# First-norm statistics on ScalarE, residual rows on TensorE, and a new order around the last heads of a decoder layer

**Profiler page.** One profiled execution on the slowest core, in us unless ns is written; L12 is line 12 of the kernel. 1 busy time (PEld: TensorE's weight loads), 2 busy tenths in 40 slices (PEclk: granted clock), 3 DMA queues, 4 the chain that ended last, 5 costly groups with the idle time before them and its releaser, 6 DMA issues.

```text
span 1476.2 us, 32470 instructions
## 1 busy us (share of the span) xinstructions
PE 1311.0 (89%) x9538; PEld 890.4 (60%) x9539; DVE 946.7 (64%) x2514; ACT 702.5 (48%) x1307; POOL 688.1 (47%) x1231
## 2 busy tenths in 40 slices
PE   5688979889799798897989699998999999999993
PEld 3235545445454454554535376667888888888882
DVE  4888868778686786886853464445555555655551
ACT  2464765645656556466563466663233223223320
POOL 4271552724616337146251347762555455555541
PEclk8699999999999899999999899999999999999997
DMA  4000130300302103002050448762223322322334
GB/s 153 30 1 29 35 110 2 115 29 1 125 18 93 50 1 115 29 21 94 1 172 14 176 140 161 197 149 72 43 50 46 46 47 45 50 43 50 46 46 129
DMA packets 61782, 102.31 MB, mean 69 GB/s; under 512 B 7712, under 2 KB 51182, under 8 KB 59198
## 3 DMA queue, kind: packets, MB, share of 16 engines
q1 hardware_dynamic: 44685, 80.99, 18.2%
q0 software_dynamic: 17024, 20.53, 9.1%
HBM read 74.30 MB, written 31.60 MB: 72 GB/s over the span
## 4 chain that ended last, share of the span: by engine, by line
PE 64%; DVE 13%; issue 8%; POOL 7%; ACT 4%; DMA 1%; DVEq 0%; SPq 0%; POOLq 0%; ACTq 0%
PE ps L1911 14%; PE ps L1897 14%; PE ps L1658 6%; PE ps L1823 5%; PE ps L1808 5%; PE ps L1572 4%; PE ps L1647 4%; PE ps L1618 3%; DVE ps L659 3%; POOL weights_region L1357 2%; POOL weights_region L1336 2%; PE ps L1600 2%; DVE work_region L659 1%; PE ps L1560 1%; PE ps L1885 1%
## 5 line engine op out<-in xcount | busy, mean ns | idle before, releaser
L1276 ACT ACTIVATE work_region<-ps,bup 128x256 f32<-128x256 f32 x312 | 131.1, 471 | 312.2 <-PE ps L1897 307.0
L659 DVE CUSTOM_DVE_ANT_0 ps<-ps,work_region 128x512 f32<-128x512 f32 (+3 forms) x512 | 234.5, 523 | 18.1 <-PE ps L1572 16.0
L1911 PE MATMUL ps<-weights_region,work_region 128*128 x1872 | 218.8, 273 | 5.3 <-issue 1.0
L1897 PE MATMUL ps<-work_region,weights_region 128*128 128x256 f16 x1872 | 213.6, 275 | 1.1 <-DVE work_region L1005 1.1
L1357 POOL TENSOR_SCALAR_AFFINE_SELECT weights_region<-weights_region 128x128 f32<-128x128 f32 x512 | 149.6, 322 | 117.5 <-ACT weights_region L1099 114.5
L1099 ACT ACTIVATE weights_region<-ps 128x512 f32<-128x512 f32 (+1 forms) x256 | 167.1, 703 | 75.0 <-PE ps L1600 73.9
L1911 PEld LDWEIGHTS ps<-weights_region,work_region 128*128 128x128 f16 x1872 | 177.0, 98 | 38.3 <-issue 17.3
L1897 PEld LDWEIGHTS ps<-work_region,weights_region 128*128 x1872 | 184.5, 99 | 23.9 <-issue 1.3
L1491 POOL DMA_INDIRECT res_dram<-work_region,g_dest x78 | 135.0, 1730 | 80.8 <-DVE work_region L1027 62.9
L1572 PE MATMUL ps<-weights_region 128*128 128x512 f16 (+3 forms) x512 | 112.4, 313 | 19.3 <-DVE work_region L659 17.6
L1647 PE MATMUL ps<-work_region,weights_region 128*128 128x512 f32 x256 | 119.4, 607 | 4.2 <-ACT work_region L1105 4.2
(11 more groups left out here) (174 smaller groups left out, 2096.6 us busy)
## 6 DMA issues: line engine op xcount, KB each, us to landing
work_region<-in_x SPq DMA_DIRECT2D x16, 512.0 KB, 4.0
weights_region<-in_ctx SPq DMA_DIRECT2D x8, 1024.0 KB, 6.9
weights_region<-in_ctxT SPq DMA_DIRECT2D x8, 1024.0 KB, 9.0
work_region<-in_wu SPq DMA_DIRECT2D x8, 1024.0 KB
work_region<-in_wd SPq DMA_DIRECT2D x8, 1024.0 KB, 8.1
work_region<-in_xT SPq DMA_DIRECT2D x8, 512.0 KB, 4.3
x_dram<-work_region SPq DMA_DIRECT2D x8, 512.0 KB, 3.5
xh_dram<-work_region SPq DMA_DIRECT2D x8, 512.0 KB, 3.2
```

The lines of the kernel that those rows point to most:

```text
L659: ins = nc.vector.tensor_tensor_reduce(ps[:, 3 + r, c:c + w], ps[:, 3 + r, c:c + w], mask[:, T - w:T], 1.0, -BIG, ALU.add, ALU.max, mx[:, ...
L1897: ins = nc.tensor.matmul(ps[:, f // 2, (f % 2) * MB:(f % 2 + 1) * MB], weights[:, 0, w, bass.ds(e, 1), c:c + P].rearrange("p o n -> p (o n)"),
L1911: ins = nc.tensor.matmul(ps[:, 4 + u, i * C:(i + 1) * C], a[:, f, i * P:(i + 1) * P], weights[:, 1, w, bass.ds(e, 1), f * C:(f + 1) * C].r ...
```

**Timings so far.**

- median of three runs: 1475.21 us (1474.15 to 1475.26)
- the profiled execution, its own time: 1477.97 us
- its span: 1476.2 us
- busy in the span: PE, DVE, ACT, POOL: 1311.0, 946.7, 702.5, 688.1 us
- chain that ended last: PE, DVE, issue, POOL, ACT: 64, 13, 8, 7, 4%
- one middle batch, from one `take` of the first four heads to the next: 98.65 us

**Computes.**

```python
x = x + attn(layernorm(x), W_kqv, W_proj, q_norm_w, k_norm_w)
#   k, q, v = split(layernorm(x) @ W_kqv.T); q, k = rms_norm(rope(q)), rms_norm(rope(k))
#   softmax(causal(q @ k.T / sqrt(16))) @ v, then @ W_proj.T
x = x + xattn(layernorm(x), ctx, ctx, ctx)
#   (gelu(xn @ ctx.T) * (xn @ ctx.T)) @ ctx
x = x + ffn(layernorm(x), gate_w, gate_bias, Wu, bu, Wd, bd, sWu, sbu, sWd, sbd)
#   sum over the 2 best of 8 experts of share * (gelu(xn @ Wu.T + bu) @ Wd.T + bd), + 0.1 * shared
```

**Modification.**

- The first norm's sums leave VectorE (`norm1`) and become ScalarE activations with an accumulated output, for batch `b + 2` during `finish(b)`; GpSimd makes mean and root from them there. `x_in` is loaded apart from `xT`.
- The residual rows enter the projection's bank by a product with the identity (`rows_in`) ahead of the projection; VectorE's `residual1` is gone, statistics and norm read PSUM, and ScalarE copies the sum to `res`. All of `tr2` goes through bank 4.
- Rope of tile 2 (`rope_sin`, `rope_add`) stands behind GpSimd's last selects, `xh_low` two heads earlier; on ScalarE the roots of tiles 0 to 2 come a head earlier, `aug_high(0)` at head 13, the root of tile 3 ahead of `v_out`.
- `qk` of tile 3 stands at head 14, `values` of group 2 at head 13, the second `tr3` pair at heads 12 and 14 with a second bank, `v` of tiles 2 and 3 behind the projection.
- QT of tiles 0 and 2 is copied by ScalarE.
- One middle batch leaves the loop and is written out.

```diff
-        PROJ_BANK = (0, 1, 2, 0)
-        TR2_BANK = (4, 1, 2, 0)
+        PROJ_BANK = (0, 1, 2, 3)
+        TR2_BANK = 4
...
 # VectorE
-            def residual1(b, i):
-                if i == 0:
-                    dve.wait_ge(res_loaded, at(b, 16, 16))
+            def moments2(b, i):
                 dve.wait_ge(proj_done, at(b, NT, i + 1))
-                nc.vector.tensor_tensor(res[:, i, :], res[:, i, :], ps[:, PROJ_BANK[i], 0:C], ALU.add).then_inc(x1_ready, 1)
-                dve.wait_ge(x1_ready, at(b, NT, i + 1))
-                moments(res, i, "norm", norm_step, b, NORM, var_ready)
+                link(nc.vector.bn_stats(stats[:, i, :], ps[:, PROJ_BANK[i], 0:C]), "norm", norm_step, b, NORM)
+                dve.sem_inc(passed, 1)
+                nc.vector.bn_aggr(mv[:, i, :], stats[:, i, :]).then_inc(var_ready, 1)
...
                 if before is not None:
                     norm3(before, 2)
+                    norm3(before, 3)
                 divide(b, 0)
-                if before is not None:
-                    norm3(before, 3)
                 if more:
-                    norm1(n)
                     rope_in(n, 0)
                     rope_in(n, 1)
                 take(b, 1)
                 divide(b, 1)
                 if more:
                     rope_in(n, 2)
-                    rope_inverse(n, 0)
-                    rope_norm(n, 0)
+                    for i in range(2):
+                        rope_inverse(n, i)
+                        rope_norm(n, i)
                 take(b, 2)
                 divide(b, 2)
                 if more:
-                    rope_inverse(n, 1)
-                    rope_norm(n, 1)
                     aug_low(n, 0)
-                    rope_inverse(n, 2)
-                    rope_norm(n, 2)
-                    aug_low(n, 1)
                 if before is not None:
                     router(before)
+                if more:
+                    rope_in(n, 3)
+                    aug_low(n, 1)
                 take(b, 3)
                 divide(b, 3)
                 if more:
-                    query_T(n, 0)
+                    rope_inverse(n, 2)
+                    rope_norm(n, 2)
...
                 if more:
-                    rope_in(n, 3)
                     query_T(n, 1)
                     aug_low(n, 2)
+                    rope_inverse(n, 3)
+                    rope_norm(n, 3)
                 for f in range(NF):
                     activate(b, f, act)
                     if more:
-                        if f == 0:
-                            rope_inverse(n, 3)
-                            rope_norm(n, 3)
                         if f == 1:
-                            query_T(n, 2)
                             aug_low(n, 3)
...
 # ScalarE
+            def total1(b, i):
+                sc.wait_ge(x_loaded, at(b, 16, 16))
+                nc.scalar.activation(xn[:, i, :], x_in[:, i, :], ACT.Identity, accum_out=sum1[:, i:i + 1]).then_inc(sum1_ready, 1)
+
+            def spread1(b):
+                sc.wait_ge(mean1_ready, at(b, 1, 1))
+                for i in range(NT):
+                    nc.scalar.activation(xn[:, i, :], x_in[:, i, :], ACT.Square, bias=mean1[:, i:i + 1], scale=1.0 / 16,
+                                         accum_out=var1[:, 0, i:i + 1]).then_inc(sq1_ready, 1)
...
             def norm2_T(b, i):
                 sc.wait_ge(tr2_done, at(b, NT, i + 1))
                 nc.scalar.copy(x2T[:, :, i * P:(i + 1) * P],
-                               ps[:, TR2_BANK[i], 0:C].rearrange("p (k t) -> p k t", k=KC)).then_inc(x2T_ready, 1)
+                               ps[:, TR2_BANK, 0:C].rearrange("p (k t) -> p k t", k=KC)).then_inc(x2T_ready, 1)
+                nc.scalar.copy(res[:, i, :], ps[:, PROJ_BANK[i], 0:C]).then_inc(x1_ready, 1)
...
-                        if h == 13:
+                        if h == 12:
                             for i in range(3):
                                 rope_root(n, i)
-                        if h in (14, 15):
-                            aug_high(n, h - 14)
+                        if h == 13:
+                            aug_high(n, 0)
                 if more:
                     qk_out(n, 3)
+                    aug_high(n, 1)
+                    rope_root(n, 3)
                     v_out(n, 0, b)
                     key_T(n, 0)
+                    query_T(n, 0)
                     aug_high(n, 2)
...
                 if more:
                     key_T(n, 1)
-                    rope_root(n, 3)
                 for f in range(NF):
...
                         if f == 1:
                             aug_high(n, 3)
                             key_T(n, 2)
+                            query_T(n, 2)
                         if f == 3:
                             key_T(n, 3)
+                        if f >= 4 and stats:
+                            total1(b + 2, f - 4)
+                if stats:
+                    spread1(b + 2)
+                    sc.wait_ge(sq1_ready, at(b + 2, NT, NT))
...
 # GpSimd
                 for h in range(CUT, H):
                     causal(b, h)
+                    if more and h in (9, 11):
+                        rope_sin(n, (h - 9) // 2)
                     if before is not None:
                         if h == 8:
                             root3(before, 3)
-                        if h in (10, 11):
-                            xh_low(before, h - 8)
-                    if more:
-                        if h == 9:
-                            root1(n)
-                            rope_sin(n, 0)
-                        if h == 10:
-                            rope_add(n, 0)
-                        if h == 11:
-                            rope_sin(n, 1)
-                        if h == 12:
-                            rope_add(n, 1)
-                            rope_sin(n, 2)
-                        if h == 13:
-                            rope_add(n, 2)
+                        if h in (9, 10):
+                            xh_low(before, h - 7)
+                    if more and h in (10, 11):
+                        rope_add(n, h - 10)
                 if more:
+                    rope_sin(n, 2)
+                    rope_add(n, 2)
                     rope_sin(n, 3)
+                    rope_add(n, 3)
...
 # TensorE
+            def rows_in(b, i):
+                if i == 0:
+                    pe.wait_ge(res_loaded, at(b, 16, 16))
+                nc.tensor.matmul(ps[:, PROJ_BANK[i], 0:C], ident[:], res[:, i, :], start=True, stop=False)
...
             def tr2(b, i):
                 pe.wait_ge(xn2_ready, at(b, NT, i + 1))
+                if i >= 1:
+                    pe.wait_ge(x2T_ready, at(b, NT, i))
...
-                    if before is not None and h in (12, 13):
-                        tr3(before, h - 10, b)
-                    if more:
-                        if h in (8, 9, 11, 15):
-                            i = (8, 9, 11, 15).index(h)
-                            qk(n, i, b, before)
-                        if h in (12, 13):
-                            v(n, h - 12, b)
-                    if h == 14:
-                        values(b, 2, before)
-                        if before is not None:
-                            gate(before, n if more else None)
+                    if more and h in (8, 9, 11):
+                        qk(n, (8, 9, 11).index(h), b, before)
+                    if before is not None and h in (12, 14):
+                        tr3(before, h // 2 - 4, b, n if more else None)
+                    if h == 13:
+                        if more:
+                            v(n, 0, b)
+                            v(n, 1, b)
+                        values(b, 2)
+                    if more and h == 14:
+                        qk(n, 3, b)
+                    if before is not None and h == 15:
+                        gate(before)
                 values(b, NG - 1)
                 if more:
+                    pe.wait_ge(cos_ready, at(n, NT, NT))
+                for i in range(NT):
+                    rows_in(b, i)
+                if more:
                     augT(n, 0, b, before)
-                    v(n, 2, b)
                 for i in range(NT):
                     project(b, i)
                 if more:
+                    v(n, 2, b)
                     v(n, 3, b)
```

More of the change, by code:

```diff
@@ L423, in batch @@
                     if g == 0 and first:
-                        load_next(0)
+                        next_x(0)
+                        next_xT(0)
+                    if g == 2 and more:
+                        next_x(b + 1)
                     if g == 2 and last:
@@ L557, in link @@
                 dve.wait_ge(signal, at(b, per, steps[kind]))
[L559 to L584, removed]
+            FRONT, NORM, DIVIDE = NT * 2, NT, NG * 2
             def rope_in(b, i):
@@ L738, in begin, with finish @@
                 take(b, 0)
-            def finish(b, more, before):
```

(79 more changed lines are left out.)

65 lines of the change are left out of this document (35 added, 30 removed).

**Forecast.** Fixed-order chains on GpSimd, ScalarE and VectorE end four stretches per batch where no engine is full; 3.5 + 1 + 1 + 1.5 = 7 us, seven batches 49 us, less 4: 1475 - 45 = 1430 us, 8 in 10 between 1408 and 1454.

**Outcome.** Change in run time: -3.0%.

The changed kernel took 1430.51 us (median of 4 runs, 1430.01 to 1433.84) against 1474.68 us before (4 runs, 1468.67 to 1475.26): a ratio of 0.9703, with a 95% interval of 0.9676 to 0.973. It is 44 us faster, and the forecast of 1430 us holds.

A forecast was written before the change was run, and what follows sets the result against it.

The forecast's parts named there:

- Heads and the wait for the last selects: First stretch, from head 8: most of TensorE's 2.25 and 3.14 us waits for GpSimd should go; 3.5 us per batch won.
- Last values to the projection: Second stretch: the clock may hold if the wait shrinks, but four residual products add TensorE work; 1 us won.
- Second norm: Third stretch: four 0.42 us residual adds leave VectorE's chain, against one transpose bank and four more ScalarE copies; 1 us won.
- Hidden rows: Fourth stretch: tile 3's root and inverse leave the chain, ScalarE's copy of tile 2's queries gives some back; 1.5 us won.
- The statistics on ScalarE: First norm's statistics, moved to ScalarE: claimed to fall where ScalarE waits; no size given.
- the ends: Outside the seven batches that carry a next one: some 4 us lost, taken off the 49 us.

**Why the prediction was right.**

**The main cause is GpSimd's order.** The forecast was 1430 us, the change measured 1430.51 us against 1474.68 us before. What it named first, work in GpSimd's order that holds the causal selects, is what the whole gain hangs on: with the first norm's statistics and root put back in their old places, and tile 2's rope put back between the selects, but all other parts of the change kept, the kernel took 1476.17 us, 0.9993 of the time before. Put back one at a time, the rope cost 21.4 us and the statistics 21.6 us: they stand in one chain and add. In the kernel before, moving tile 2's rope alone won 14.3 us (1461.09 us); the statistics alone were not tried there, and putting them back also brings VectorE's own work for them and the old loads of `x`. That GpSimd passes their delay on to the selects is read from its timeline, which in the kernel before, in a middle batch from head 9 on (start, duration, instruction, count, idle before it and what ended that), shows that chain:

```profile
372.34 2.01 POOL L1299 TENSOR_TENSOR work_region<-work_region 128x4 f32<-128x4 f32 x2 [2.80 <-DVE work_region L584]
374.30 1.69 POOL L1336 TENSOR_TENSOR weights_region<-weights_region,work_region 128x128 f32<-128x128 f32 x4
375.95 1.21 POOL L1357 TENSOR_SCALAR_AFFINE_SELECT weights_region<-weights_region 128x128 f32<-128x128 f32 x4
...
383.24 1.29 POOL L1343 TENSOR_TENSOR weights_region<-weights_region 128x512 f32<-128x512 f32 x1
384.47 1.72 POOL L1336 TENSOR_TENSOR weights_region<-weights_region,work_region 128x128 f32<-128x128 f32 x4
386.12 1.54 POOL L1357 TENSOR_SCALAR_AFFINE_SELECT weights_region<-weights_region 128x128 f32<-128x128 f32 x4
387.63 1.27 POOL L1343 TENSOR_TENSOR weights_region<-weights_region 128x512 f32<-128x512 f32 x1
388.86 3.04 POOL L1357 TENSOR_SCALAR_AFFINE_SELECT weights_region<-weights_region 128x128 f32<-128x128 f32 x8
```

From 372.34 to 391.90 us GpSimd has no gap. The root (2.01 us, after 2.80 us of standing for VectorE's statistics) and tile 2's rope (1.72 + 1.27 us) lie in it, and TensorE's last values start at 392.03 us, right behind it. What the two cost is not their own time alone: behind the wait TensorE's last values ran at a clock of 0.58 to 0.64 in six batches with the rope put back, and at 1.00 in all seven of the changed kernel. Over the seven batches, the rope put back alone cost 15.5 us in the wait and 6.0 us in the values behind it, the statistics 12.2 us in heads and wait and 6.9 us in the values. The kernel after, in the same part of its own batch:

```profile
455.44 2.91 POOL L1392 TENSOR_SCALAR_AFFINE_SELECT weights_region<-weights_region 128x128 f32<-128x128 f32 x8
458.63 1.49 POOL L1392 TENSOR_SCALAR_AFFINE_SELECT weights_region<-weights_region 128x128 f32<-128x128 f32 x4 [0.29 <-ACT weights_region L1095]
460.30 0.54 POOL L1392 TENSOR_SCALAR_AFFINE_SELECT weights_region<-weights_region 128x128 f32<-128x128 f32 x2 [0.18 <-ACT weights_region L1095]
461.00 0.54 POOL L1392 TENSOR_SCALAR_AFFINE_SELECT weights_region<-weights_region 128x128 f32<-128x128 f32 x2 [0.17 <-ACT weights_region L1095]
461.51 1.70 POOL L1371 TENSOR_TENSOR weights_region<-weights_region,work_region 128x128 f32<-128x128 f32 x4
```

Now each select waits for ScalarE's exponential, and tile 2's rope begins when the last one is done.

**Term by term, per batch.** The sum was 3.5 + 1 + 1 + 1.5 = 7 us; a usual middle batch (from 365.29 us before, from 440.01 us after) fell from 95.66 to 89.29 us, by 6.37 us. The right total is in part luck: of its four terms one was too small, one too large and one had the wrong sign.

- *Heads and the wait for the last selects, forecast 3.5 us: 5.08 us* (26.74 to 21.66 us, from the batch's first `take` to the start of the last values). Undersized: the forecast said that most of two TensorE waits would go, 2.25 us for the third norm's low half and 3.14 us for the selects, and kept TensorE's own 21.09 us as a floor. It left out that GpSimd also stood 2.80 us for VectorE's statistics, and that TensorE's busy time shrinks with the waits, since work behind a wait had run at a lower clock: 21.09 us busy at a mean clock of 0.93 in the batch that the forecast read, 19.23 us at 1.00 in one of the kernel after. What ends this stretch now is ScalarE: its exponentials, and the roots with a table load of 1.28 us on either side.
- *Last values to the projection, forecast 1 us: 1.04 us.* The clock held: the last values took 3.83 us behind a wait of 2.53 us before, and 2.36 us behind one of 1.21 us after. The four residual products (1.99 us) fill the time in which VectorE turns the values into the projection's input; with them left out the stretch took 5.48 us instead of 5.49 us, so they cost no time here. The size is luck: the clock gave 1.47 us, and the price against it, for which the forecast named the residual products, was VectorE's `take`, which started 0.8 us late behind `aug_low`.
- *Second norm, forecast 1 us won: 0.42 us lost* (8.98 to 9.40 us). This step failed, in its sign. The forecast let VectorE's chain end the stretch and the four removed adds shorten it, and counted the one transpose bank and ScalarE's copies as less. VectorE's chain shortened by only 0.18 us: the last tile was normed 7.94 us after the projection's start before, and 7.76 us after, as VectorE's first piece now stands behind the inverse and norm of the moved tile 2 and begins 1.93 us after the projection does, where it was 1.14 us. From there to the first hidden product it took 1.04 us before and takes 1.64 us now, because the last two transposes wait 0.71 and 0.55 us for ScalarE's copy out of the one bank. VectorE no longer ends the stretch: with tile 2's rope put back on GpSimd alone, VectorE's first piece began 1.12 us and its last tile was normed 6.95 us after the projection's start, and the stretch still took 9.36 us. The chain that ended last runs through TensorE and ScalarE instead: the projection, the `v` products of tiles 2 and 3 behind it (1.89 us, where before the change tile 3's stood alone with 1.03 us), then transposes and copies in turn. What the moved products, the one bank and the copies cost each was not tried. The adds themselves are worth little: put back on VectorE, with the banks kept, they lengthened the stretch by 0.33 us in a usual batch, and the kernel took 1435.91 us; part of that is the clock, as the projection's products, with a wait of 1.79 us in place of the residual ones, took 5.41 us instead of 3.72 us in three batches. The kernel before, the kernel after (L1678 is `tr2`, L1111 the copy to `x2T`), and the kernel after with tile 2's rope put back on GpSimd:

```profile
398.56 3.62 PE L1628 MATMUL ps<-work_region,weights_region 128*128 128x256 f32 x16
399.70 0.42 DVE L693 TENSOR_TENSOR work_region<-work_region,ps 128x256 f32<-128x256 f32 x1 [0.27 <-PE ps L1628]
406.09 0.41 DVE L568 TENSOR_SCALAR work_region<-work_region,mv,rstd 128x256 f32<-128x256 f32 x1 [0.81 <-POOL rstd L1306]
407.54 3.69 PE L1647 MATMUL ps<-work_region,weights_region 128*128 128x512 f32 x8 [0.54 <-ACT work_region L1105]
```

```profile
467.16 3.72 PE L1669 MATMUL ps<-work_region,weights_region 128*128 128x256 f32 x16 [0.31 <-DVE weights_region L675]
470.72 1.89 PE L1581 MATMUL ps<-work_region 128*128 128x256 f32 x8
...
473.56 0.39 PE L1678 MATMUL ps<-ident,work_region 128*128 128x128 f32 x2
474.12 0.39 ACT L1111 COPY work_region<-ps 128x256 f32<-128x256 f32 x1
...
474.37 0.55 DVE L685 TENSOR_SCALAR work_region<-ps,mv,rstd 128x256 f32<-128x256 f32 x1 [0.53 <-POOL rstd L1341]
474.65 0.41 PE L1678 MATMUL ps<-ident,work_region 128*128 128x128 f32 x2 [0.71 <-ACT work_region L1111]
475.10 0.37 ACT L1111 COPY work_region<-ps 128x256 f32<-128x256 f32 x1 [0.32 <-PE ps L1678]
475.62 0.41 PE L1678 MATMUL ps<-ident,work_region 128*128 128x128 f32 x2 [0.55 <-ACT work_region L1111]
476.06 0.37 ACT L1111 COPY work_region<-ps 128x256 f32<-128x256 f32 x1 [0.32 <-PE ps L1678]
476.56 3.70 PE L1690 MATMUL ps<-work_region,weights_region 128*128 128x512 f32 x8 [0.54 <-ACT work_region L1111]
```

```profile
479.54 3.67 PE L1671 MATMUL ps<-work_region,weights_region 128*128 128x256 f32 x16
480.66 0.43 DVE L679 BATCH_NORM_STATS2 stats<-ps 128x6 f32<-128x256 f32 x1 [0.27 <-PE ps L1671]
...
485.95 0.54 DVE L685 TENSOR_SCALAR work_region<-ps,mv,rstd 128x256 f32<-128x256 f32 x1 [0.53 <-POOL rstd L1341]
```

- *Hidden rows, forecast 1.5 us: 0.70 us* (13.36 to 12.66 us), and in two of the seven batches it became 14.36 us. The term came to half its size: tile 3's root did leave the path, but two copies of 2.02 us together (L1082, the queries) now stand ahead of the third gelu on ScalarE. With both query copies back on VectorE this stretch took 12.30 us, so they cost 0.36 us of it; but with them there the values and the norm took 0.59 us longer, and the kernel 1431.82 us: that part of the change is worth nothing either way. The two long batches are the clock's: in the kernel before none of the seven had it, and why the clock falls there is open. ScalarE's copies in a usual batch, and the stretch of the first eight products in a long batch and in a usual one (length, PE, PEld, DVE, ACT, POOL, clock, DMA, GB/s):

```profile
482.72 2.02 ACT L1082 COPY weights_region<-ps 64x1024 f16<-64x1024 f16 x2
```

```profile
385.57:390.96 5.39, 5.38 (x11) 2.27 (x12) 2.33 (x6) 2.95 (x4) 0.00 (x0) 0.68 0.00 0
476.56:480.26 3.70, 3.70 (x11) 1.70 (x12) 2.33 (x6) 2.95 (x4) 0.00 (x0) 1.00 0.00 0
```

**The rest.** The statistics on ScalarE cost nothing where they were put: that part of a batch took 40.05 us before and 40.08 us after. Seven batches fell by 40.6 us together in the two profiles (668.99 to 628.38 us from the first batch's first `take` to the last one's): 38.0 us in the six middle ones and only 2.65 us in the first, which has no third norm of an earlier batch woven in, and whose heads took 20.86 us before already. The forecast took 7 x 7 = 49 us less 4 us at the ends; seven times was too many, and the ends did not lose but won 7.3 us in these two profiles. Of the 40.6 us, 30.5 went in the heads and the wait for the last selects and 11.3 in the values; the norm lost 2.5. The two profiled spans differ by 47.9 us, a little more than the medians, as that execution of the kernel before was one of the longer ones (1477.97 us).

**One batch is a poor sample.** The batch on which the terms were sized, from 460.95 us, took 98.63 us where its neighbours took 95.7 us: the clock stood at 0.50 from its last values up to the projection, and that way took 8.84 us, in a usual batch 6.53 us. In it alone among the middle batches GpSimd also stood 0.94 us for ScalarE's last exponentials ahead of the last selects; in the other five it had no gap from the root to the last select. So the forecast's reading, that GpSimd's order ends the heads, held better for the batches that it had not read.

**What to carry to other kernels.**

An engine with a fixed order passes each piece's waits on to everything behind it: here a job of 2.0 us between GpSimd's selects also stood 2.9 us for its input; less the time for which GpSimd had stood anyway, 2.1 us of that reached the next stage in a usual batch, and what stands behind it on TensorE took 1.7 us more, at a lower clock. So look for the latest work in such an order that the next stage needs at once (the selects), and put what is needed later behind it, or compute it a batch ahead in an idle part. And undo parts in pairs: two parts that cost 21 us each alone, and the whole gain together, show a cause that a list of four parts hides.

**What the runs showed of the hardware.**

- *The clock can turn a short wait into a longer stretch.* The same last values took 2.36 us behind waits of 1.18 and 1.21 us, and 3.66, 3.83, 4.42 and 4.50 us behind waits of 3.79, 2.53, 5.13 and 3.14 us; the stretch behind the 3.14 us wait had a granted clock of 0.50, that is 1.2 GHz. The Trainium skill's page "TensorE: Matmul & The Clock Gate", section "HAM oscillation — how this bites in real kernels", says that a wait for a DMA can send TensorE back to its lower clock, so that what follows starts slow; here the waits are for GpSimd, and the trace agrees with 4.50 against 2.36 us. The wait's length alone does not decide: with the statistics put back, the same wait of 1.83 or 1.84 us was followed by 2.36 us in one batch and by 3.94 to 4.05 us in three. It is not steady from one batch to the next: after the same second norm the first hidden products ran at full clock in five batches and at a mean of 0.68 in two, for 1.7 us each.
- *VectorE slows down beside GpSimd's two-input work.* In the kernel after, the pair of subtractions of `aug_low` (the low half of split queries and keys) took 1.83 us while GpSimd ran rope, and 0.76 us without; that is why `take` of the last values starts 3.20 us after they begin, where it took 2.42 us with tile 2 moved alone. Of the pair, the one that fell wholly beside GpSimd's add took 1.50 us, the other 0.41 us. The size varies: in the kernel before, the pair took 1.01 us beside GpSimd's multiplies. Its timeline, the first pair beside GpSimd's add and the second alone:

```profile
463.11 1.83 DVE L606 TENSOR_TENSOR work_region<-weights_region,work_region 128x256 f16<-128x256 f32 x2
463.29 1.37 POOL L1378 TENSOR_TENSOR weights_region<-weights_region 128x512 f32<-128x512 f32 x1
...
476.24 0.76 DVE L606 TENSOR_TENSOR work_region<-weights_region,work_region 128x256 f16<-128x256 f32 x2
```

  The Trainium skill's page "GPSIMD Engine Reference", section "8. Key points", says that the two engines share their way into SBUF and disturb each other when VectorE reads two SBUF inputs; the trace agrees, at 1.83 against 0.76 us.
